# Reordering the prologue of an attention and channel-mix kernel: two dummy products fewer, k shifted on ScalarE, the weight product whole ahead of x, another order of the lower halves, the first t in three passes

### What does this kernel compute?

```
xn = layernorm(x)
q, k, v = xn @ Wq.T + bq, xn @ Wk.T + bk, xn @ Wv.T + bv
attn = softmax(causal(q @ k.T * 256 ** -0.5)) @ v
prev = xn shifted by one row (zeros first)
xr = mu_r * xn + (1 - mu_r) * prev
xk = mu_k * xn + (1 - mu_k) * prev
ffn = sigmoid(xr @ Wr.T) * (square(relu(xk @ Wkf.T)) @ Wvf.T)
out = x + attn + ffn
```

### What does the change do?

The constant KEEP_WARM goes from 4 to 2, and VectorE in place of GpSimd writes the zeros of the dummies. The three biases land in one tile and go through one transpose. The row sums of v move from ScalarE to VectorE, and the shift of k from VectorE to ScalarE. The product m is made whole ahead of the transposes of x. The first t runs its three passes one behind the other over all four tiles, so that each pass waits for its own operand. The transposes of r and vf move behind the first scores. The order of the lower halves on VectorE, and that of the upper halves on ScalarE, change; the first 128 columns of x are copied later; VectorE makes the four mixes of batch 0 behind the lower half of t and the first lower half of v. The rest of the kernel is the same. The diff, cut to its core:

```diff
-    KEEP_WARM = 4
+    KEEP_WARM = 2
...
+        W_LO_AT = {"m": 1, "v": 2, "kf": 3, "r": 4, "vf": 5}
...
-            pe.wait_ge(zeroed, 1)
+            pe.wait_ge(warm_zeroed, 1)
             stay_warm(WARM_UP)
             pe.wait_ge(consts_ready, 5)
-            transpose_bias(("q", "k"), rows_qk)
+            transpose_biases()
             pe.wait_ge(w_loaded["kf"], 16)
             transpose_w("kf")
             stay_warm(KEEP_WARM)
...
-                if c == 0:
-                    transpose_x(0)
-                    transpose_bias(("v",), rows_v)
             last.then_inc(w_ready, 1)
+            transpose_x(0)
             pe.wait_ge(w_shifted["v"], 2)
             transpose_w("v")
-            pe.wait_ge(w_loaded["r"], 16)
-            pe.wait_ge(w_lo_ready, W_AT["kf"])
-            transpose_w("r")
-            pe.wait_ge(w_lo_ready, W_AT["m"])
 
             pe.wait_ge(shift_ready, 2)
-            project_t(0)
-            pe.wait_ge(w_lo_ready, W_AT["v"])
-            pe.wait_ge(w_loaded["vf"], 16)
-            transpose_w("vf")
+
+            pe.wait_ge(w_hi_ready, W_AT["m"])
+            pe.wait_ge(x_hi_ready, NC)
+            t_parts = [[(halves(w_hi["m"], w_lo["m"], c, slice(d * P, (d + 1) * P)), halves(x_hi, x_lo, c, slice(0, S)))
+                        for c in range(NC)] for d in range(NC)]
+            for d in range(NC):
+                for c, ((s_hi, s_lo), (m_hi, m_lo)) in enumerate(t_parts[d]):
+                    nc.tensor.matmul(psum[:, T_BANK[d], :], s_hi, m_hi, start=(c == 0), stop=False)
+            pe.wait_ge(x_lo_ready, NC)
+            for d in range(NC):
+                for (s_hi, s_lo), (m_hi, m_lo) in t_parts[d]:
+                    nc.tensor.matmul(psum[:, T_BANK[d], :], s_hi, m_lo, start=False, stop=False)
+            pe.wait_ge(w_lo_ready, W_LO_AT["m"])
+            for d in range(NC):
+                for c, ((s_hi, s_lo), (m_hi, m_lo)) in enumerate(t_parts[d]):
+                    last = nc.tensor.matmul(psum[:, T_BANK[d], :], s_lo, m_hi, start=False, stop=(c == NC - 1))
+                last.then_inc(t_ready, 1)
+            pe.wait_ge(w_lo_ready, W_LO_AT["v"])
             project_v(0)
...
             scores(0)
+            pe.wait_ge(w_lo_ready, W_LO_AT["kf"])
+            pe.wait_ge(w_loaded["r"], 16)
+            transpose_w("r")
+            pe.wait_ge(w_loaded["vf"], 16)
+            transpose_w("vf")
             transpose_x(1)
...
             def upper_x_chunk(b, c):
-                nc.scalar.activation(x_first[:, c, :], psum[:, XT_BANK[c], 0:P], ACT.Copy, bias=UNIT)
...
             def weigh_previous(b, c):
...
+                nc.scalar.activation(x_first[:, c, :], psum[:, XT_BANK[c], 0:P], ACT.Copy, bias=UNIT)
...
+            sc.wait_ge(shift_ready, 1)
+            for o in range(NC):
+                nc.scalar.activation(raw["k"][:, o, :], raw["k"][:, o, :], ACT.Identity,
+                                     bias=shift[:, QKV["k"], o:o + 1]).then_inc(w_shifted["k"], 1)
+            upper_w("kf")
             normalise(0, (2, 3))
-            upper_w("kf")
+            upper_w("m")
             upper_x(0)
             for c in range(NC):
                 upper_x_chunk(0, c)
-            upper_w("m")
             upper_w("v")
             sc.wait_ge(mu_left_ready, 2)
             for c in range(NC):
                 weigh_previous(0, c)
-            upper_t(0)
+                upper_t(0, (c,))
+            upper_v(0, (0,))
+            normalise(1)
+            upper_mix(0, mixk, mixk_hi, mixk_ready, mixk_hi_ready, key_ready)
+            upper_v(0, (1,))
             upper_w("r")
             upper_w("vf")
-            upper_v(0, (0,))
-            upper_mix(0, mixk, mixk_hi, mixk_ready, mixk_hi_ready, key_ready)
-            upper_v(0, (1,))
-            normalise(1)
             upper_mix(0, mixr, mixr_hi, mixr_ready, mixr_hi_ready, gate_ready)
...
+            nc.vector.memset(probs[:, 0:2 * P], 0.0).then_inc(warm_zeroed, 1)
             statistics(0)
+            dv.wait_ge(total_ready, 2 * NC)
             prepare(("q", "k"), 1)
+
+            shift_rows("q")
             dv.wait_ge(rstd_ready, 1)
...
+            dv.wait_ge(w_loaded["v"], 16)
+            nc.vector.tensor_reduce(row_total[:, QKV["v"], :], raw["v"], AX.X, ALU.add).then_inc(total_ready, 1)
+            dv.wait_ge(total_ready, 2 * NC + 1)
             prepare(("v",), 2)
-            lower_w("kf")
+            shift_rows("v")
+            lower_w("m")
+            for c in range(NC):
+                lower_x(0, c)
             dv.wait_ge(mu_loaded, 32)
...
+            lower_w("v")
+            statistics(1)
+            lower_t(0)
+            lower_v(0, (0,))
             for c in range(NC):
-                lower_x(0, c)
-            lower_w("m")
-            lower_w("v")
-            mix(0, 0)
-            statistics(1)
-            mix(0, 1)
-            lower_t(0)
-            lower_w("r")
-            lower_w("vf")
-            lower_v(0)
+                mix(0, c)
+            lower_w("kf")
+            lower_v(0, (1,))
...
             maxima(0)
+            lower_w("r")
+            lower_w("vf")
```

More of the change, by code:

```diff
@@ L103, in attention_and_channel_mix_kernel @@
         QKV = {"q": 0, "k": 1, "v": 2}
-        rows_qk, rows_v = sb("rows_qk", [2 * NC, P]), sb("rows_v", [NC, P])
+        bias_rows = sb("bias_rows", [3 * NC, P])
         shift = sb("shift", [P, 3, NC])
@@ L171, in attention_and_channel_mix_kernel @@
         y_ready = sem("y_ready")
+        warm_zeroed = sem("warm_zeroed")
         total_ready, mean_ready, shift_ready = sem("total_ready"), sem("mean_ready"), sem("shift_ready")
@@ L320, in stay_warm, with transpose_biases @@
                     nc.tensor.matmul(psum[:, 1, 0:2 * P], probs[:, 0:P], probs[:, 0:2 * P], start=True, stop=True)
-            def transpose_bias(names, rows):
-                for n in names:
+            def transpose_biases():
+                for n in QKV:
                     pe.wait_ge(b_loaded[n], 16)
-                at = NC * QKV[names[0]]
-                k = NC * len(names)
-                nc.tensor.transpose(psum[:, BIAS_BANK, at:at + k], rows[:, :], ident[0:k, 0:k]).then_inc(bias_ready, 1)
-            pe.wait_ge(zeroed, 1)
+                nc.tensor.transpose(psum[:, BIAS_BANK, 0:3 * NC], bias_rows[:, :], ident[0:3 * NC, 0:3 * NC]).then_inc(bias_ready, 1)
+            pe.wait_ge(warm_zeroed, 1)
             stay_warm(WARM_UP)
             pe.wait_ge(consts_ready, 5)
-            transpose_bias(("q", "k"), rows_qk)
+            transpose_biases()
             pe.wait_ge(w_loaded["kf"], 16)
@@ L404, in gates @@
                 if b == 0:
-                    pe.wait_ge(w_lo_ready, W_AT["r"])
+                    pe.wait_ge(w_lo_ready, W_LO_AT["r"])
                 pe.wait_ge(mixr_lo_ready, b + 1)
@@ L424, in channel_mix @@
                 if b == 0:
-                    pe.wait_ge(w_lo_ready, W_AT["vf"])
+                    pe.wait_ge(w_lo_ready, W_LO_AT["vf"])
                 pe.wait_ge(mixr_ready, min(b + 2, B))
@@ L469, in _ @@
             sc.preload_act_table(ACT.Exp)
-            for n in ("q", "k", "v"):
+            for n in ("q", "k"):
                 sc.wait_ge(w_loaded[n], 16)
@@ L643, in lower_t, with lower_v @@
                                             ALU.subtract).then_inc(t_lo_ready, 1)
-            def lower_v(b):
-                for h in range(2):
+            def lower_v(b, halves=range(2)):
+                for h in halves:
                     dv.wait_ge(v_hi_ready, 2 * b + h + 1)
@@ L657, in prepare @@
                 these = slice(QKV[names[0]], QKV[names[-1]] + 1)
-                dv.wait_ge(total_ready, NC * (QKV[names[-1]] + 1))
                 nc.vector.tensor_scalar(neg_mean_w[:, these, :], row_total[:, these, :], -1.0 / D, None, ALU.mult).then_inc(mean_ready, 1)
-                dv.wait_ge(bias_ready, at)
+                dv.wait_ge(bias_ready, 1)
                 dv.wait_ge(mean_ready, at)
@@ L664, in prepare, with shift_rows @@
                 dv.wait_ge(shift_ready, at)
[L665 to L668, removed]
+            def shift_rows(n):
+                for o in range(NC):
+                    nc.vector.tensor_scalar(raw[n][:, o, :], raw[n][:, o, :], shift[:, QKV[n], o:o + 1],
+                                            UNIT if n == "q" else 1.0, ALU.add, ALU.mult).then_inc(w_shifted[n], 1)
+            nc.vector.memset(probs[:, 0:2 * P], 0.0).then_inc(warm_zeroed, 1)
             statistics(0)
+            dv.wait_ge(total_ready, 2 * NC)
             prepare(("q", "k"), 1)
+            shift_rows("q")
             dv.wait_ge(rstd_ready, 1)
@@ L708, in transpose_prob_squares @@
                 dv.wait_ge(prob_squares_moved, 16 * NB * (b + 1))
-                if b > 0:
+                if b == 0:
+                    dv.wait_ge(w_lo_ready, len(W_LO_AT))
+                else:
                     dv.wait_ge(attn_added, 4 * b)
@@ L771, in _ @@
         def _(gp):
```

(6 more changed lines are left out.)

### Where does the old version spend its time?

The page is one execution under the profiler, slowest core; times in us unless marked ns, Lnnn a source line. Parts: engine busy times, 40 slices in busy tenths (PEclk is TensorE's granted clock), DMA queues, the critical chain, the costliest instruction groups (busy, mean ns, idle before and its releaser), DMA issues.

```text
span 364.7 us, 7107 instructions
## 1 busy us (share of the span) xinstructions
PE 358.7 (98%) x2446; PEld 334.6 (92%) x2446; DVE 314.9 (86%) x672; ACT 270.5 (74%) x608; POOL 210.8 (58%) x175
## 2 busy tenths in 40 slices
PE   8899999999999999999999999999999999999996
PEld 7799999999899999989999998999999899999986
DVE  4798989899998988999898999988899998687826
ACT  4799788695967859597795969779596977957640
POOL 5065738285673828567382956828395582637561
DMA  8506556475654647575554747556472744636003
GB/s 270 187 7 142 177 133 181 145 179 164 155 173 119 184 150 185 150 169 174 125 171 154 190 132 182 157 141 174 156 188 59 198 122 110 176 104 132 2 0 115
DMA packets 130291, 53.15 MB, mean 146 GB/s; under 512 B 108618, under 2 KB 126544, under 8 KB 130256
## 3 DMA queue, kind: packets, MB, share of 16 engines
q1 hardware_dynamic: 129552, 52.18, 52.3%
q10 hardware_dynamic: 544, 0.52, 0.4%
q0 software_dynamic: 160, 0.01, 0.0%
HBM read 27.14 MB, written 25.56 MB: 144 GB/s over the span
## 4 chain that ended last, share of the span: by engine, by line
PE 96%; DVE 3%; issue 0%; ACT 0%; DVEq 0%; POOL 0%; POOLq 0%
PE psum L272 30%; PE psum L270 30%; PE psum L271 30%; PE psum L320 2%; PE psum L373 2%; PE psum L285 1%; DVE mixk L629 0%; DVE stats L602 0%; DVE mixr L633 0%; PE psum L399 0%; DVE t_lo L642 0%; DVE x_lo L622 0%; PE psum L340 0%; PE psum L313 0%; DVE raw_w L667 0%
## 5 line engine op out<-in xcount | busy, mean ns | idle before, releaser
L821 POOL TENSOR_TENSOR x_all<-x_all,gate 128x512 f32<-128x512 f32 x30 | 38.3, 1297 | 94.8 <-DVE x_all L720 94.8
L553 ACT ACTIVATE probs<-psum,neg_max 128x512 f32<-128x512 f32 (+1 forms) x64 | 33.5, 525 | 37.4 <-DVE neg_max L702 37.4
L803 POOL TENSOR_TENSOR mixk_lo<-mixk,mixk_hi 128x1024 fp32r<-128x1024 f32 x16 | 38.7, 2419 | 24.6 <-ACT mixk_hi L510 24.6
L270 PE MATMUL psum<-v_hi,pT_hi 128*128 128x256 f32 x160 | 46.5, 290 | 0.0
L272 PE MATMUL psum<-v_hi,pT_lo 128*128 128x256 f32 x160 | 45.2, 283 | 0.0
L271 PE MATMUL psum<-v_lo,pT_hi 128*128 128x256 f32 x160 | 45.2, 283 | 0.0
L836 POOL TENSOR_TENSOR act_lo<-act,act_hi 128x512 fp32r<-128x512 f32 x32 | 40.8, 1297 | 0.0
L803 POOL TENSOR_TENSOR mixr_lo<-mixr,mixr_hi 128x1024 fp32r<-128x1024 f32 x16 | 38.5, 2407 | 1.0 <-ACT mixr_hi L510 1.0
L270 PE MATMUL psum<-w_hi_vf,act_hi 128*128 128x256 f32 x128 | 36.3, 284 | 0.0
L832 POOL TENSOR_TENSOR act<-relu 128x512 f32<-128x512 f32 x32 | 32.7, 1044 | 6.1 <-ACT relu L560 6.1
L272 PE MATMUL psum<-w_hi_vf,act_lo 128*128 128x256 f32 x128 | 36.2, 283 | 0.0
(11 more groups left out here) (116 smaller groups left out, 1267.6 us busy)
## 6 DMA issues: line engine op xcount, KB each, us to landing
prob_rows<-probs SPq DMA_DIRECT2D x15, 640.0 KB, 2.9
raw_w<-prob_rows SPq DMA_DIRECT2D x60, 160.0 KB, 3.7
x_all<-in_L_attn_x SPq DMA_DIRECT2D x15, 512.0 KB, 4.4
out<-x_all SPq DMA_DIRECT2D x15, 512.0 KB, 3.7
xn_rows<-xn SPq DMA_DIRECT2D x14, 512.0 KB, 2.6
raw_qk<-xn_rows SPq DMA_DIRECT2D x56, 128.0 KB, 3.0
x_all<-in_L_attn_x SPq DMA_DIRECT2D x2, 256.0 KB, 3.8
out<-x_all SPq DMA_DIRECT2D x4, 128.0 KB, 1.7
```

The costliest lines, as they stand in the source:

```text
L270: nc.tensor.matmul(dst, s_hi, m_hi, start=(n == 0), stop=False)
L553: nc.scalar.activation(probs[:, PROB_AT[i]:PROB_AT[i] + (i + 1) * P], score_tile(i, (i + 1) * P), ACT.Exp, bias=neg_max[:, i:i + 1], accum ...
L803: nc.gpsimd.tensor_tensor(lo[:, :, :], whole[:, :, :], f32(hi[:, :, :]), ALU.subtract).then_inc(lo_ready, 1)
L821: nc.gpsimd.tensor_tensor(x_all[:, b % SLOTS, two, :], x_all[:, b % SLOTS, two, :], gate[b % 2][:, two, :], ALU.add).then_inc(y_ready, 1)
```

### What were the times without the change?

| | |
|---|---|
| median of 3 runs | 366.18 us (365.98 to 367.42) |
| the profiled execution | 366.52 us, span 364.7 us |
| granted TensorE clock | 1.00 |
| busy: PE (TensorE) | 358.7 us, 98% |
| busy: DVE (VectorE) | 314.9 us, 86% |
| busy: ACT (ScalarE) | 270.5 us, 74% |
| busy: POOL (GpSimd) | 210.8 us, 58% |
| PE busy in 0 to 5, 5 to 10, 10 to 15, 15 to 20, 20 to 25 us | 3.90, 5.00, 4.15, 4.73, 4.96 us |
| PE busy in 100 to 300 us | 200.00 us |

### What happened to the run time?

New time over old: 1.0018, so close to no change.

The changed kernel takes 367.25 us, the median of 22 runs (366.82 to 367.81); the kernel before, run beside it, 366.56 (365.98 to 367.91, 22 runs). The ratio is 1.0018 with a 95% interval of 1.0012 to 1.0025: 0.7 us slower, a small difference but one clear of its interval. The profiled execution took 367.28 us, with a span of 365.5 us (364.7 before) at a granted clock of 1.00. PE is busy for 357.9 us, DVE 306.4, ACT 272.1 and POOL 210.0.

What follows compares the result with a forecast made beforehand. TensorE was taken as the bound, the time moving with the first key product. TensorE's gain alone gave 1.6 us; about 1.4 us waiting for the exponential left 0.2 us won: 366.0 us, range 364.8 to 367.3.

Steps and rivals of the forecast that it cites:

- What bounds the kernel: TensorE, 98% busy; the time moves by as much as the start of batch 0's first key product, 26.27 us before.
- The gain on TensorE: Ahead of the key product: two of four dummies and a 1.12 us wait go; alone that would give 1.6 us.
- The wait of 1.12 us ahead of it: On TensorE ahead of the first t, for the lower half of m; claimed to go, first t at 13.0 us.
- The wait at the first exponential: TensorE ahead of the key product, which takes the first exponential's bank: about 1.4 us of waiting in a new place.
- the first exponential, 0.67 us and its sum, ends at 26.0 to 26.3: End of ScalarE's in-order list behind v, r, vf and upper mixr; the key product then starts at 26.1 us.
- The strongest way to be slower: Three biases in one transpose: a late third slides the prologue by up to 2 us, to 368.2 us; slower: chance 0.08.

### Why was the prediction wrong?

The prediction said 0.2 us faster, 366.0 us; 0.7 us slower was measured, 367.25 against 366.56. That lies within the stated range of 364.8 to 367.3, but on the side that it did not forecast.

**The main cause of the measured outcome** is that the new order of the lists makes ScalarE idle ahead of the first exponential, for 0.89 us until the last mix and for 0.52 us until the transposes of r, and the first key product of the channel mix needs the bank that this exponential frees. TensorE reaches the key product about 0.9 us sooner than before and then waits 1.49 us; before there was no such wait, and the product starts at 27.13 us in place of 26.27. Shown by a run: with two mixes in a gap of VectorE's list and the upper mixr ahead of the upper halves of r and vf on ScalarE, no instruction added or taken away, that wait falls to 0.54 us and the kernel takes 365.95 us, a ratio of 0.9982 (0.9973 to 0.9991) to the kernel before where the change alone has 1.0018 (1.0012 to 1.0025). So this order costs 1.3 us; a smaller part of the loss, taken up below, may lie in a later start.

**What bounds the kernel** was right: the time moves with the start of that key product. It moved by 0.86 us, the span by 0.8.

**The gain on TensorE** was seen rightly in kind: the transposes of x ahead of the key product were forecast to end 1.6 us ahead of the old start of that product. Their end is recorded at 24.52 + 1.12 = 25.64 us and not at 24.7. More than half of that is the first t, which started at 13.54 and not at 13.0. The wait of 1.12 us ahead of it, which was to go, shrank to 0.79 and is now for the upper half of x. With four dummies put back the kernel took 367.92 us, so the two dummies alone are a gain of about 0.7.

**The wait at the first exponential** was named, with 1.4 us for its length, and 1.49 was measured. The step that failed is the term "the first exponential, 0.67 us and its sum, ends at 26.0 to 26.3". It ended at 27.0. Two parts were too small, each by about half a microsecond. The start was late: the first t came at 13.54 and not at 13.0, prevk at 14.58 and not at 14.0, and mixk was whole at 22.2 and not at 21.5. And the sum set the upper half of r behind that of v as though it were ready; it waited another 0.52 us for transposes that now stand behind the scores and behind the lower half of kf. From the first t to the key product the forecast had 13.1 us (13.0 to 26.1), and 13.59 were measured; the 0.54 by which t was late is the rest of the 1.03 us by which the key product was missed. With the first two mixes made earlier and nothing else, the wait for the transposes of r grew to 1.29 us and the kernel still took 367.01 us. A term of an in-order list has to be followed to each operand's own producer. One reading was wrong without harm to the sum: before, mixk was whole at 19.04 + 0.74 = 19.78 us; at 20.4 the last mixr ended.

**The strongest way to be slower**, a late third bias that moves the prologue by up to 2 us, to 368.2 us, did not happen at that size. Whether a smaller part of it did is open. With the bias of v loaded and transposed by itself again the kernel took 367.14 us at the same ratio, 1.0018, though that edit put the key product 0.38 us later behind the product m; so some 0.4 us may have been won ahead of m, an estimate about as large as its own uncertainty. In two of seven traces, those whose first dummies ended earliest (7.02 and 7.13 us), the third bias did hold up the start, by 0.53 and 0.32 us.

**What stays open**: how much of the half microsecond by which the start was later than forecast belongs to the change. The first transpose of the biases came at 7.20 us before and at 7.77 after, and the key product came 19.07 us behind it before and 19.36 after: of the 0.86 us, 0.57 lie in the start of these two executions and 0.29 behind it, where the new order costs more than the two dummies give. Of the 0.57, 0.09 is that VectorE's zeros let the dummies begin later. How much of the rest belongs to the third bias, and how much is chance, is not shown: the nine first dummies ended at 7.26 us in the one trace of before and at 7.02 to 8.30 in seven traces that share the new start, so a single trace cannot tell.

### What carries over to other kernels?

When work is reordered to let the bottleneck engine run sooner, look for the next semaphore that it will meet, and follow that one back through the in-order list of the engine that gives it, asking of each entry whether its operand is ready when the list comes to it. An idle gap in a helper's list can cost the bottleneck time if its next operand stands behind that gap: here a better order of two helpers' lists gave back 1.3 us. Fill such gaps with work that is ready; putting work behind the urgent instruction instead moved the wait to the next stage here, and ended 0.7 us slower alone and, together with the earlier mixes, 0.9 us short of the better order.

### What did the runs show of the hardware that was not expected?

The same nine dummies (18 passes) at the start took from 5.83 to 7.11 us in seven traces of kernels that start alike: 5.83, 5.94, 6.35, 6.49, 6.61, 6.90 and 7.11. The timeline of PE in the changed kernel, in stretches of a microsecond, shows two speeds:

```profile
2.63 1.91 PE L323 MATMUL psum<-probs 128*128 128x256 f32 x4
...
6.66 1.03 PE L323 MATMUL psum<-probs 128*128 128x256 f32 x4
```

Four passes take 1.91 us early and 1.03 us late, starts 0.43 and 0.21 us apart, with TensorE busy from its first dummy on. The first pass at the quick pace starts at 4.69 us in the earliest of the seven traces and at 7.27 in the latest. The ratio is that of the two levels of TensorE's clock, 1.2 and 2.4 GHz; that the clock is behind it is inferred, for the profile gives the granted clock as 1.00 throughout. The Trainium skill, "TensorE: Matmul & The Clock Gate", section "Part 1: The HAM clock gate", says that the point at which the rate doubles varies by half a microsecond to either side from run to run; here the seven lie 2.58 us apart, which is more. In the two traces where it can be compared, those of the changed kernel and of the one with four dummies, the key product comes 17.78 us behind the product m, which starts at 9.35 and at 9.98 us; so it is to be expected that such a spread passes into the time, where the 22 runs of the changed kernel lie between 366.82 and 367.81 us. Effects of a few tenths need many runs, or a trace read from its own start.
